# Storing the kept sums through SyncE's queue, one step later, in place of GpSimd's queue

**Profile.** One profiled execution on the slowest core, in us unless ns is written; L12 is line 12 of the kernel. 1 busy time (PEld: TensorE's weight loads), 2 busy tenths in 40 slices (PEclk: granted clock), 3 DMA queues, 4 the chain that ended last, 5 costly groups with the idle time before them and its releaser, 6 DMA issues.

```text
span 2193.1 us, 23155 instructions
## 1 busy us (share of the span) xinstructions
PE 2143.7 (98%) x9408; PEld 1770.4 (81%) x9408; DVE 1774.2 (81%) x1336; ACT 1140.4 (52%) x1125; POOL 173.0 (8%) x216
## 2 busy tenths in 40 slices
PE   8989999999999999999999999999999999999996
PEld 6867888888887888888888888888888887888875
DVE  7669889877868988897778789889867877988792
ACT  4456544565745544355575645566444554444542
POOL 0010000010100010000000110001000110000100
PEclk9999999999999999999999999999999999999998
DMA  9999665997998999586895998788784799579966
GB/s 350 306 298 346 165 204 160 312 304 240 294 303 273 353 275 284 179 262 211 238 316 166 327 341 241 230 248 232 229 242 139 230 306 273 162 184 249 242 140 118
DMA packets 72138, 546.80 MB, mean 249 GB/s; under 512 B 8608, under 2 KB 8608, under 8 KB 8608
## 3 DMA queue, kind: packets, MB, share of 16 engines
q0 software_dynamic: 30528, 222.31, 46.1%
q1 hardware_dynamic: 41216, 322.98, 37.4%
q10 hardware_dynamic: 288, 0.02, 0.0%
HBM read 406.87 MB, written 188.74 MB: 272 GB/s over the span
## 4 chain that ended last, share of the span: by engine, by line
PE 79%; DMA 8%; issue 6%; DVE 5%; ACT 1%; POOL 0%; SPq 0%; POOLq 0%; DVEq 0%; ACTq 0%
PE ps L711 26%; PE ps L713 26%; PE ps L712 26%; DMA w_raw<-w_enc 4%; DMA w_raw<-w_dec 2%; DVE w_lo L610 1%; DVE a_lo L602 1%; DMA a_raw<-f_raw 1%; DMA w_raw<-w_pre 1%; DVE quarter L679 1%; DVE a_raw L633 1%; ACT a_hi L544 0%; DVE a_raw L631 0%; POOL x_hat L473 0%; DVE w_raw L647 0%
## 5 line engine op out<-in xcount | busy, mean ns | idle before, releaser
L711 PE MATMUL ps<-a_hi,w_hi 128*128 128x512 f32 x3136 | 1224.5, 390 | 32.9 <-issue 21.1
L712 PE MATMUL ps<-a_lo,w_hi 128*128 128x512 f32 x3136 | 1223.1, 390 | 0.0
L713 PE MATMUL ps<-a_hi,w_lo 128*128 128x512 f32 x3136 | 1222.8, 390 | 0.0
L544 ACT ACTIVATE a_hi<-a_raw 128x1024 fp32r<-128x1024 f32 x392 | 414.3, 1057 | 690.2 <-PE ps L713 686.1
L602 DVE TENSOR_TENSOR a_lo<-a_raw,a_hi 128x1024 fp32r<-128x1024 f32 x392 | 477.9, 1219 | 350.6 <-ACT a_hi L544 350.3
L711 PEld LDWEIGHTS ps<-a_hi,w_hi 128*128 128x128 f32 x3136 | 590.4, 188 | 160.1 <-issue 37.4
L713 PEld LDWEIGHTS ps<-a_hi,w_lo 128*128 128x128 f32 x3136 | 590.5, 188 | 123.2
L712 PEld LDWEIGHTS ps<-a_lo,w_hi 128*128 128x128 f32 x3136 | 590.6, 188 | 122.4
L610 DVE TENSOR_TENSOR w_lo<-w_raw,w_hi 128x1024 fp32r<-128x1024 f32 x392 | 477.5, 1218 | 3.6 <-ACT w_hi L547 3.6
L547 ACT ACTIVATE w_hi<-w_raw 128x1024 fp32r<-128x1024 f32 x392 | 410.0, 1046 | 82.0 <-DVE w_raw L654 48.4
L679 DVE TENSOR_TENSOR quarter<-ps,quarter 128x1024 f32<-128x1024 f32 x328 | 389.4, 1217 | 37.4 <-PE ps L713 37.2
(11 more groups left out here) (24 smaller groups left out, 275.6 us busy)
## 6 DMA issues: line engine op xcount, KB each, us to landing
w_raw<-w_enc SPq DMA_DIRECT2D x48, 1024.0 KB, 13.4
w_raw<-w_dec SPq DMA_DIRECT2D x48, 1024.0 KB, 12.9
a_raw<-f_raw SPq DMA_DIRECT2D x40, 1024.0 KB, 7.2
a_raw<-xT SPq DMA_DIRECT2D x32, 1024.0 KB, 10.6
f_raw<-quarter SPq DMA_DIRECT2D x32, 1024.0 KB, 13.9
x_hat<-quarter POOLq DMA_DIRECT2D x32, 1024.0 KB, 13.1
a_raw<-x_sum SPq DMA_DIRECT2D x24, 1024.0 KB, 7.1
w_raw<-w_enc POOLq DMA_DIRECT2D x24, 1024.0 KB, 12.3
```

The lines of the kernel that those rows point to most:

```text
L544: act.activation(a_hi[:, r, :], slot(0, u, A_OF[pos])[:, cols], ACT.Copy).then_inc(a_hi_made, 1)
L711: pe.matmul(bank, w_hi[:, r, w], a_hi[:, r, x], start=start, stop=False, skip_group_check=True)
L712: pe.matmul(bank, w_hi[:, r, w], a_lo[:, r, x], start=False, stop=False, skip_group_check=True)
L713: last = pe.matmul(bank, w_lo[:, r, w], a_hi[:, r, x], start=False, stop=stop, skip_group_check=True)
```

**Timings so far.**

| what | value |
|---|---|
| profiled execution, time | 2194.95 us |
| its span | 2193.1 us |
| TensorE busy | 2143.7 us (98%), 9408 matmuls |
| VectorE busy / ScalarE busy | 1774.2 us (81%) / 1140.4 us (52%) |
| mean granted TensorE clock | 0.993 |
| GpSimd's queue (q0) | 222.31 MB, 46.1% of 16 DMA engines |
| SyncE's queue (q1) | 322.98 MB, 37.4% of 16 DMA engines |
| kept stores (line 453) | 36 of 1 MB, the first issued at 120.6 us, the last at 1793.9 us |
| first matmul at | 10.7 us |

**Reference program.**

```python
# x (2048, 2, 1024), W_enc (2, 1024, 4096), W_dec (2, 4096, 1024), all float32
f = relu(einsum('bld,ldf->bf', x, W_enc) + b_enc)
x_hat = einsum('bf,lfd->bld', f, W_dec) + b_dec
```

**Modification.** The function `keep` moves from GpSimd's program to SyncE's, with the same wait for the sum and the same semaphore. Its calls come at other places: blocks 11 of both sides at position 4 in place of 3, block 12 of side 1 at position 5 in place of 3; block 21 of side 0, blocks 12 and 22, and those of position 0 stay at the position that they had. On SyncE they stand behind the loads of their position and ahead of the output stores.

```diff
@@ SyncE
+            def keep(u, side, b):
+                if u >= OUTERS or not is_kept(u, side):
+                    return
+                name = OUTER[u % len(OUTER)][side]
+                wait_loaded(sp, side, u, b)
+                sp.dma_start(source(u, side, name, b), slot(side, u, b)).then_inc(kept[side][SLOT[side][u][b]], 16)
@@ SyncE, in the loop over the steps, after the loads of pos 4
+                if pos == 4:
+                    keep(v, 0, "11")
+                    keep(v, 1, "11")
+                if pos == 5:
+                    keep(v, 1, "12")
+                    keep(v, 0, "21")
+                if pos == 6:
+                    keep(v, 0, "12")
+                    keep(v, 1, "22")
+                if pos == 0 and u > 0:
+                    keep(u, 0, "22")
+                    keep(u, 1, "21")
                 for job in OUTPUT_AT.get(step - 1, []):
                     if job[1] != ONTO:
                         store(*job)
@@ GpSimd
-            def keep(u, side, b):
-                if u >= OUTERS or not is_kept(u, side):
-                    return
-                name = OUTER[u % len(OUTER)][side]
-                wait_loaded(pool, side, u, b)
-                pool.dma_start(source(u, side, name, b), slot(side, u, b)).then_inc(kept[side][SLOT[side][u][b]], 16)
@@ GpSimd, in the loop over the steps
                 if pos == 3:
-                    keep(v, 0, "11")
-                    keep(v, 1, "11")
-                    keep(v, 1, "12")
                     add_term(v, 0, "21")
                 if pos == 4:
                     add_term(v, 0, "12")
                     add_term(v, 1, "22")
                 if pos == 5:
-                    keep(v, 0, "21")
                     add_term(v, 0, "22")
                     add_term(v, 1, "21")
-                if pos == 6:
-                    keep(v, 0, "12")
-                    keep(v, 1, "22")
-                if pos == 0 and u > 0:
-                    keep(u, 0, "22")
-                    keep(u, 1, "21")
```

**Estimate beforehand.** The prediction took TensorE to bound the kernel and summed 2194.7 - 2 (loads landing earlier) + 2 (kept stores delayed) to about 2195 us, 8 in 10 between 2187 and 2203.

**After the run.** The kernel now needs 1.1% more time.

The kernel after takes 2221.03 us (median of 5 runs, 2220.44 to 2223.62) against 2196.67 us before (median of 5 runs): the ratio is 1.0108, 95% interval 1.0088 to 1.0128, so it is slower by about 24 us. The profiled execution of after took 2223.62 us.

What follows compares the result with a forecast made beforehand.

Steps and rivals of the forecast that it cites:

- TensorE bounds the kernel, and the change can only alter stalls: Whole kernel: away from stalls TensorE takes 427.40 us for 1886 matmuls, idle 0.6 us of 428; no matmul, byte or add changes.
- The early stall can't be reached: First stalled stretch, 10.56 us idle: mostly a weight load landing at 115.2 us, before the first kept store at 120.6 us.
- The stores of the first blocks move behind the loads, which may then land earlier: ScalarE's late loads become stalls; with first blocks' stores behind them they may land earlier, saving about 2 of roughly 6 us.
- Three more megabytes ahead: SyncE's queue, three heaviest products: stores of left 21 and right 12 delayed by some microseconds, costing about 2 us in all.
- its strong form: VectorE waits for these blocks' late stores at three products, about 4 us each: 2207 us; slower by over 0.3% given 0.24.
- The landing that was carried over: Time a kept store already takes in the kernel before: 17.2 us, at most 25.7.
- GpSimd, rid of its waits, starts adds sooner: GpSimd no longer waits for sums before storing (70.0 us for weights alone); later adds and output stores may start microseconds sooner.
- SyncE's own waits for the sums fall where it would wait anyway: SyncE's program: its waits for sums before kept stores fall mostly where it would wait anyway; no size given.

**Why the prediction was wrong.**

The main cause of the 24 us: at each of the three heaviest outer products, those that keep the sums of both operands, three of the kept stores, 3 MB, go out 15 to 25 us later and then stand in a full queue ahead of transfers that others wait for. At the last of these products, in the first 40 us after GpSimd's first add, the DMA engines moved 9.2 MB after the change and 11.4 MB before, and were busy for 0.93 of the time in place of 0.98. From 40 to 80 us both queues had work, the adds of GpSimd's queue took 68.3% of the engines, and SyncE's queue needed about 7.5 us for each megabyte, so the 3 MB held up what stood behind them by some 22 us (an estimate from that rate). With all stores on SyncE's queue but these three issued as soon as their sums were there, the kernel took 2203.72 us against 2198.38 us of the kernel before, timed beside it; with these three alone put back on GpSimd's queue, 2202.88 us. Both leave a ratio of 1.0026 to 1.0028 in place of 1.0108. That their time of issue carries about three quarters of the loss is shown by these two runs; how much of it is the 2 us in which the DMA engines had nothing to do, and how much the place in the queue, was not taken apart.

Point by point:

- *TensorE bounds the kernel, and the change can only alter stalls.* Right. Its idle time rose by 21.9 us in the profiled executions, and its busy time by another 6.8 us. The extra busy time follows the stalls: TensorE stood still for 11.7 us up to 1822.5 us, the granted clock was 0.50 from 1817 to 1823 us and 0.51 from 1823 to 1828 us, and 1.00 again from 1828 us, so the first matmuls behind the stall ran at 1.2 GHz in place of 2.4. The prediction had no term for it.
- *The early stall can't be reached.* Right: the stretch from 110 to 172 us has 10.94 us of TensorE's idle time after and 10.56 before.
- *The stores of the first blocks move behind the loads, which may then land earlier, worth about 2 us.* Missed. ScalarE's waits for weight loads before it negates them stayed level (57.2 and 54.3 us for the two kinds, 54.5 and 55.8 before). Loads that leave ahead of the stores gained nothing that ended a stall, and the loads of position 0 now stand behind them: for one of these, near 1832 us, ScalarE waited 18.9 us, its longest such wait (10.9 before).
- *"Three more megabytes ahead" delay the stores of left 21 and right 12 (block 21 of the left operand, block 12 of the right) by some microseconds at three products, about 2 us in all.* This is the step that failed. The mechanism was named, and its strong form, 4 us at each product, was given as 2207 us, but the term was mis-sized. Left 21 landed 36.8, 37.6 and 46.9 us after its issue, VectorE waited for it for 45.9 us in four pieces, the longest 16.6 us, and TensorE, whose prepared chunks covered only a part, stood still for 6.4, 6.1 and 11.7 us at the three products, where the prediction had 2 us in all. The landing that was carried over, 17.2 us, belongs to a store in GpSimd's queue of the old order. Behind 3 MB of other stores and two loads in SyncE's queue, at 7.5 us for each megabyte, the four stores issued between 1770.3 and 1771.9 us landed after 26.0 to 46.9 us. And the 3 MB delay not those two blocks alone but whatever stands behind them.
- *Under that step lay an unsaid one:* that with the DMA engines full, the order of the stores matters and their time does not. The engines were full in part because of these stores: with them late, the busy share in the 40 us behind the first add fell from 0.98 to 0.93. "One step later" read like 11 us of TensorE's time (2193 us for 196 steps); SyncE, which waits for splits first, made it 15 to 25 us.
- *GpSimd, rid of its waits, starts adds sooner.* It did, a little: at the last heavy product its fourth add came 23.4 us after the first, in place of 25.5. This brought nothing that the time shows.
- *SyncE's own waits for the sums fall where it would wait anyway.* The runs are in line with this: with all those waits kept and the three stores issued at once, three quarters of the loss went, and with SyncE's program as before and the stores late on GpSimd, half of the loss was there (2210.41 us).

That VectorE waits for left 21 was the easiest thing to read in the profile after, and not the main cause. With left 21 put first in SyncE's queue its waits fell from 45.9 to 1.0 us, and the kernel still took 2216.08 us, since ScalarE then waited 18.7 us for a weight load behind the stores; it had waited 18.9 us for the same load in the kernel after, unseen beside the wait for left 21. With left 21 alone back on GpSimd it took 2218.29 us. In every order that was tried with the three stores late, something with a deadline was late; the order picked which, and the kernels took 2210 to 2223 us.

The queue matters once the stores are late. On SyncE's queue at the old positions (22 us after GpSimd's first add) they held up the loads behind them, ScalarE waited 17.9 us for one of these, and the kernel took 2223.26 us; late on GpSimd's queue (25 to 35 us after that add) it took 2210.41 us. The Trainium skill, "DMA: Bandwidth & Descriptors", section "Queues, rings and completion order", says that each DMA engine takes turns between the queues that have work and consumes each ring in order. This case's trace agrees: from 1777 to 1817 us, while the adds kept GpSimd's queue busy, the two queues moved 5.69 and 5.56 MB, and four stores in SyncE's ring landed one after another over 22 us.

Open: the 0.26 to 0.28% that both kernels with early stores still lose. In both, the stores of left 21, left 12 and right 22 stand ahead of the loads of position 0 in SyncE's queue, and ScalarE waits 10.2 or 10.3 us for one of those loads near 1812 us. Before, it waited 10.9 us for another load near 1838 us, so this alone settles nothing. Putting those stores back as well was not tried.

**What to carry to other kernels.**

A store that nobody reads soon can still be urgent: it is work for the DMA engines, and if it is held back while they have room, it comes due when they have none, ahead of transfers that are waited for. Before a transfer is moved "one step" to another engine's program, see on the timeline when that engine gets there, and add up what the DMA engines have to do in the stretch before and behind, in their time and not in bytes. When the profile names one late transfer in a full stretch, look for others that are late at the same time, and move it first in one run before believing it: if most of the loss stays, that one transfer was not the cause.

**What the runs showed of the hardware.**

An accumulating DMA took the engines about twice as long for each byte counted as a plain one. In the kernel after, only adds moved from 1739 to 1753 us, and from 1824 to 1832 us only plain loads and stores of SyncE's queue; the engines were full in both (columns: window in us, its length, busy us and instructions of TensorE, its weight loads, VectorE, ScalarE and GpSimd, then granted clock, DMA share, GB/s):

```profile
1739.00:1753.00 14.00, 14.00 (x63) 11.59 (x62) 14.00 (x11) 7.00 (x7) 1.70 (x2) 1.00 1.00 206
1824.00:1832.00 8.00, 8.00 (x29) 6.41 (x28) 8.00 (x7) 0.23 (x1) 0.00 (x0) 0.76 1.02 424
```

So 206 GB/s of adds and 424 GB/s of plain transfers are each a full set of engines, and GB/s alone doesn't tell how full they are. Beside that, the kind of queue made no difference that could be measured for the same three stores at nearly the same early time (ratio 1.0028 through SyncE's queue, 1.0026 through GpSimd's). The Trainium skill, "DMA: Bandwidth & Descriptors", section "Issuing engines are not separate DMA queues", says that DMAs run on the same engines whoever starts them; these two runs are in line with it.
